# First-layer bias moved from a matmul to ScalarE's activation, and the high/low split to VectorE, in a graph-attention layer

### What is the reference?

```python
h = relu(layernorm(x))
xp = (h @ W).reshape(n, H, HD)                 # H = 8 heads
e = leaky_relu(a_src[src] + a_dst[dst], 0.2)   # edges and self loops
alpha = softmax of e over the edges of each dst
out = segment_sum(alpha * xp[src], dst) + bias
r = out + h
hn = (r - mean(r)) / sqrt(var(r) + 1e-5) * ln_g + ln_b
y = x + relu(hn @ W1 + b1) @ W2 + b2
```

### What was edited?

ScalarE's relu takes the bias as a column per half of the outputs and writes float32 to a new buffer `up`. VectorE casts `up` to the high part and subtracts that from `up` for the low part. The bias matmuls go, and TensorE may write the bank again when ScalarE has read it. In the set-up the bias row of the first layer becomes a column, `b1e`.

```diff
@@ set-up
-                nc.vector.tensor_tensor(row_f[:, 1], pb[:, 0, 0:D], row_f[:, 1], ALU.add).then_inc(folded, 1)
+                nc.vector.tensor_tensor(b1e[:], pb[:, :, 0], b1col[:], ALU.add)
@@ last stage
+            up = sb("up", [P, 2, KC, CH], F32, st)
+            up_made = sem("up_made", st)
@@ last stage, VectorE
                     if u.live:
                         j = u.slot(2)
+                        if u.after(2):
+                            dve.wait_ge(times_w2, 2 * (u.n - 1))
+                        for c in range(KC):
+                            dve.wait_ge(up_made, 2 * u.n + c + 1)
+                            nc.vector.tensor_copy(uT[0][:, j, c], up[:, j, c]).then_inc(uT_high, 1)
                         for c in range(KC):
                             dve.wait_ge(uT_high, 2 * u.n + c + 1)
-                            if u.after(2) and c == 0:
-                                dve.wait_ge(times_w2, 2 * (u.n - 1))
-                            nc.vector.scalar_tensor_tensor(uT[1][:, j, c], p2[:, c], 0.0, uT[0][:, j, c].bitcast(F32), ALU.max, ALU.subtract).then_inc(uT_low, 1)
+                            nc.vector.tensor_tensor(uT[1][:, j, c], up[:, j, c], uT[0][:, j, c].bitcast(F32), ALU.subtract).then_inc(uT_low, 1)
@@ last stage, ScalarE
                         if u.after(2):
                             act.wait_ge(uT_low, 2 * (u.n - 1))
-                            act.wait_ge(times_w2, 2 * (u.n - 1))
                         for c in range(KC):
                             act.wait_ge(times_w1, 2 * u.n + c + 1)
-                            nc.scalar.activation(uT[0][:, j, c], p2[:, c], ACT.Relu).then_inc(uT_high, 1)
+                            nc.scalar.activation(up[:, j, c], p2[:, c], ACT.Relu, bias=b1e[:, c:c + 1]).then_inc(up_made, 1)
@@ last stage, TensorE
                         if m.after(1):
-                            pe.wait_ge(uT_low, 2 * m.n)
+                            pe.wait_ge(up_made, 2 * m.n)
                         for o_ in range(KC):
                             for n, (d, e) in enumerate(THREE):
                                 for c in range(KC):
-                                    nc.tensor.matmul(p2[:, o_], w1p[e][:, c, o_ * P:(o_ + 1) * P], nT[d][:, j, c],
-                                                     start=(n == 0 and c == 0), stop=False)
-                            nc.tensor.matmul(p2[:, o_], b1_rows[:, o_ * P:(o_ + 1) * P], ones_rows[:], start=False, stop=True).then_inc(times_w1, 1)
+                                    ins = nc.tensor.matmul(p2[:, o_], w1p[e][:, c, o_ * P:(o_ + 1) * P], nT[d][:, j, c],
+                                                           start=(n == 0 and c == 0), stop=(n == 2 and c == KC - 1))
+                            ins.then_inc(times_w1, 1)
```

More of the change, by code:

```diff
@@ L117, in gat_kernel @@
         w2p = [sb(f"w2p{k}", [P, KC, D], F32R) for k in range(2)]
-        b1_rows = sb("b1_rows", [P, D], F32R)
+        b1e = sb("b1e", [P, KC])
         bias_rows = sb("bias_rows", [P, D], F32R)
@@ L144, in gat_kernel @@
             lbcol = sb("lbcol", [P, KC], F32, st)
[L145 to L148, removed]
+            b1col = sb("b1col", [P, KC], F32, st)
+            row_f = sb("row_f", [P, D], F32, st)
+            row_high = sb("row_high", [P, D], F32R, st)
+            row_low = sb("row_low", [P, D], F32, st)
+            row_part = sb("row_part", [P, D], F32, st)
             ones_f = sb("ones_f", [P, CH], F32, st)
@@ L169, in _ @@
                 by_row = "(c p) n -> p c n"
-                for k, v in enumerate((bias, b1)):
-                    sp.dma_start(row_f[:, k], v.rearrange("(a n) -> a n", a=1).broadcast_to([P, D])).then_inc(loaded, 16)
+                sp.dma_start(row_f[:], bias.rearrange("(a n) -> a n", a=1).broadcast_to([P, D])).then_inc(loaded, 16)
                 sp.dma_start(wf[:], w.rearrange(by_row, p=P)).then_inc(loaded, 16)
@@ L177, in _ @@
                 sp.dma_start(b2b[:], b2.rearrange("(a n) -> a n", a=1).broadcast_to([P, D])).then_inc(loaded, 16)
-                for col, v in ((gcol, ln_g), (lbcol, ln_b)):
+                for col, v in ((gcol, ln_g), (lbcol, ln_b), (b1col, b1)):
                     for c in range(KC):
@@ L216, in _ @@
             def _(dve):
-                dve.wait_ge(loaded, 16 * 12)
+                dve.wait_ge(loaded, 16 * 13)
                 for c in range(KC):
@@ L244, in _ @@
                 dve.wait_ge(turned0, 1)
-                nc.vector.tensor_tensor(row_f[:, 1], pb[:, 0, 0:D], row_f[:, 1], ALU.add).then_inc(folded, 1)
+                nc.vector.tensor_tensor(b1e[:], pb[:, :, 0], b1col[:], ALU.add)
+                nc.vector.tensor_copy(row_high[:], row_f[:]).then_inc(folded, 1)
                 dve.wait_ge(folded, 6)
-                nc.vector.tensor_copy(row_high[:], row_f[:]).then_inc(folded, 1)
-                dve.wait_ge(folded, 7)
                 nc.vector.tensor_tensor(row_low[:], row_f[:], row_high[:].bitcast(F32), ALU.subtract)
                 nc.vector.tensor_scalar(row_part[:], row_high[:].bitcast(F32), ident[:, 0:1], None, ALU.mult).then_inc(folded, 1)
-                dve.wait_ge(folded, 8)
-                for k, rows_of in enumerate((bias_rows, b1_rows)):
-                    nc.vector.scalar_tensor_tensor(rows_of[:], row_low[:, k], ident[:, 1:2], row_part[:, k], ALU.mult, ALU.add)
+                dve.wait_ge(folded, 7)
+                nc.vector.scalar_tensor_tensor(bias_rows[:], row_low[:], ident[:, 1:2], row_part[:], ALU.mult, ALU.add)
             @block.scalar
@@ L262, in _ @@
             def _(pe):
[L263 to L266, removed]
+                pe.wait_ge(loaded, 16 * 13)
+                for o in range(KC):
+                    for c in range(KC):
+                        ins = nc.tensor.matmul(pb[:, o, 0:1], w1f[:, c, o * P:(o + 1) * P], lbcol[:, c:c + 1],
+                                               start=(c == 0), stop=(c == KC - 1))
                 ins.then_inc(turned0, 1)
```

### What does the profiler show before the change?

How to read it: one execution, slowest core, us unless ns; L and a number is a source line. 1 busy time by engine, 2 the same in 40 slices (tenths; PEclk the granted TensorE clock), 3 DMA queues, 4 the chain that set the end, 5 groups by cost and what they waited for, 6 DMA issues and landing times. The chain is left out here.

```text
span 3696.8 us, 82948 instructions
## 1 busy us (share of the span) xinstructions
PE 3239.9 (88%) x20502; PEld 2807.3 (76%) x20572; DVE 2644.8 (72%) x8373; ACT 2301.4 (62%) x5441; POOL 2455.7 (66%) x2667
## 2 busy tenths in 40 slices
PE   6999999999577777777777775799999999999999
PEld 6999999999354555555555453699999999999998
DVE  7888888888455555555555554877777777777776
ACT  6999999999222222222222222888888888888885
POOL 3555555555565555655555553988888888888884
PEclk9999999999788777788787876899999999999999
DMA  6999999999422222222222222666666666666663
GB/s 237 378 379 379 379 380 379 380 378 372 138 78 82 73 77 78 77 81 76 78 76 77 80 73 80 218 229 230 225 230 227 226 231 224 227 229 224 229 230 115
DMA packets 295864, 754.02 MB, mean 204 GB/s; under 512 B 36791, under 2 KB 138805, under 8 KB 295733
## 3 DMA queue, kind: packets, MB, share of 16 engines
q1 hardware_dynamic: 261236, 669.95, 50.6%
q0 software_dynamic: 34496, 82.74, 7.9%
HBM read 384.59 MB, written 367.97 MB: 204 GB/s over the span
## 5 line engine op out<-in xcount | busy, mean ns | idle before, releaser
L525 PE MATMUL p<-wx,hT 128*128 128x272 f32 x4704 | 712.5, 293 | 0.0
L525 PEld LDWEIGHTS p<-wx,hT 128*128 128x128 f32 x4704 | 635.5, 189 | 0.0
L1097 PE MATMUL p<-nT,w1p 128*128 128x512 f32 x2352 | 610.6, 395 | 6.9 <-DVE uT L961 6.9
L1085 PE MATMUL p<-w2p,uT 128*128 128x256 f32 x4704 | 598.0, 283 | 0.9 <-DVE y L991 0.9
L1085 PEld LDWEIGHTS p<-w2p,uT 128*128 128x128 f32 x4704 | 563.2, 189 | 1.2 <-issue 1.1
L1014 POOL TENSOR_TENSOR r<-hs_,msg 128x1024 f32<-128x1024 f32 x196 | 472.0, 2408 | 94.6 <-issue 58.4
L1097 PEld LDWEIGHTS p<-nT,w1p 128*128 128x128 f32 x2352 | 429.2, 188 | 92.9 <-issue 7.1
L701 ACT ACTIVATE stt<-pS 128x8 f32<-128x8 f32 x196 | 34.7, 177 | 727.8 <-DVE stt L804 720.4
L459 POOL TENSOR_TENSOR norm<-ven,half 128x4 f32<-128x4 f32 x196 | 203.3, 1037 | 416.5 <-issue 374.6
L1017 POOL TENSOR_TENSOR xb<-xs_,b2b 128x1024 f32<-128x1024 f32 x196 | 469.9, 2398 | 0.0
L646 POOL DMA_INDIRECT state_rows<-new,taken_r x196 | 198.0, 1010 | 366.6 <-DVE weight L843 201.3
(11 more groups left out here) (147 smaller groups left out, 7054.5 us busy)
## 6 DMA issues: line engine op xcount, KB each, us to landing
xp_rows<-ev SPq DMA_DIRECT2D x196, 544.0 KB, 4.4
state_rows<-es SPq DMA_DIRECT2D x196, 544.0 KB, 5.5
xs<-in_x SPq DMA_DIRECT2D x196, 512.0 KB, 6.2
xs_<-in_x SPq DMA_DIRECT2D x196, 512.0 KB, 3.3
msg<-state_rows SPq DMA_DIRECT2D x196, 512.0 KB, 5.5
out<-y SPq DMA_DIRECT2D x196, 512.0 KB, 4.4
mask_rows<-mk SPq DMA_DIRECT2D x49, 384.0 KB, 2.9
mks<-mask_rows SPq DMA_DIRECT2D x49, 384.0 KB, 3.4
```

Of the source, the lines that this page charges most:

```text
L525: nc.tensor.matmul(p1[:, q, 0:DX], hT[d][:, j, c, q * P:(q + 1) * P], wx[e][:, c], start=(n == 0 and c == 0), stop=False)
L1085: ins = nc.tensor.matmul(p3[:, q // 2, (q % 2) * D:(q % 2 + 1) * D], uT[d][:, j, c, q * P:(q + 1) * P], w2p[e][:, c], start=(n == 0 and c ...
L1097: nc.tensor.matmul(p2[:, o_], w1p[e][:, c, o_ * P:(o_ + 1) * P], nT[d][:, j, c], start=(n == 0 and c == 0), stop=False)
```

### How long did it take before?

| | before |
|---|---|
| median of 3 runs | 3699.02 us (3696.59 to 3701.26) |
| profiled execution: time, span | 3698.67 us, 3696.8 us |
| TensorE, whole span | 3239.9 us busy (88%) |
| 2700 to 3100 us: TensorE (granted clock 1.00) | 400.00 us busy |
| the same stretch: VectorE | 318.56 us busy |
| the same stretch: ScalarE | 346.08 us busy |
| the same stretch: GpSimd | 356.03 us busy |

### Faster or slower?

Slower: a run takes 7.5% more time than it did.

The kernel takes 3976.4 us (3975.6 to 3978.3, 4 runs) against 3700.1 us before: 7.5% slower, ratio 1.0747 (95% interval 1.0729 to 1.0766). Nothing is lost ahead of the last stage. From the first to the last of the 196 tiles' statistics on VectorE, a tile takes (3932.7 - 2299.9) / 195 = 8.37 us; before it took (3650.6 - 2306.3) / 195 = 6.89 us.

A forecast was written before the change was run, and what follows sets the result against it. The prediction took VectorE's new operations and GpSimd's additions, excluding each other, as the last stage's bound: 7.04 + 1.2 = 8.2 us a tile against 6.9, over 196 tiles 3699 + 255 = 3954 us; it said 3940 us, range 3740 to 4130 us.

The forecast's parts named there:

- TensorE sets the pace before, and the bias matmuls are worth 0.46 us a tile: Last stage: TensorE always busy, 6.90 us a tile; without two bias matmuls of 0.23 us each, 6.44 us.
- VectorE's own work would rise to 6.35 us a tile, which still fits: Last stage, VectorE: 5.49 - 1.38 + 2.24 = 6.35 us busy a tile, by itself under TensorE's 6.44 us.
- VectorE's operations are held by GpSimd's additions: Last stage: VectorE operations with both inputs in SBUF wait while GpSimd adds, as one lasting 2.31 us instead of 0.15.
- Both casts and subtractions are held: Last stage, VectorE: subtractions (0.69 us) have the held form; casts (0.43 us) expected to be held, or hold GpSimd, too.
- GpSimd's two additions and VectorE's new operations go strictly in turn, 4.8 + 2.24 = 7.04 us, and half an addition of further hold, 1.2 us, makes 8.2 us a tile: Last stage: 7.04 us a tile exclusive, VectorE's other work held 1.2 us more; 8.2 us a tile, an estimate.
- TensorE would have gaps, and its granted clock may fall: Last stage: TensorE, busy throughout before, would get gaps, and its granted clock might fall; no size given.
- The other side: Last stage: VectorE's operations slip between GpSimd's additions, TensorE bounds at 6.44 us a tile, 3609 us; chance of faster 0.14.

The follow-up runs named there:

- the run made to cut it: The kernel after, with VectorE's aggregation of the statistics moved in front of the casts, same instructions on every engine: 4047.0 us, ratio 1.0944.

### Why was the prediction right, and where its sum was not?

The main cause: VectorE's new operations read only SBUF, and the first cast of each tile is held while one of GpSimd's additions runs, the one that adds the second bias to the input (`xb`). A tile of the last stage takes 8.37 us in place of 6.89 us. Its two casts take 2 x 1.467 = 2.93 us, where the same form took 0.428 us each in the set-up: 2.08 us of hold a tile. With the casts and subtractions reading the bank instead (ScalarE writes bias and relu back into it, and TensorE waits for the subtractions again), the kernel took 3675 us in place of 3976 us, though VectorE's casts read more slowly from there.

- *TensorE sets the pace before, and the bias matmuls are worth 0.46 us a tile.* Right: with them alone left out the kernel took 3613 us, 87.5 us less than before; 3609 us had been named for it. None of this gain shows in the change. With the split on VectorE alone and the matmuls kept, a tile took 8.37 us, the same as with both halves, since TensorE has no part in the loop that sets the period.
- *VectorE's own work would rise to 6.35 us a tile, which still fits.* Right in kind, 0.36 us too much: it is busy 383.65 us in 400 / 8.41 = 47.6 tiles, 8.07 us, of which 2.08 us is hold, so 5.99 us. The sum added the means of single instructions, but instructions that follow each other overlap in the trace: two subtractions take 1.28 us, not 2 x 0.69 us.
- *VectorE's operations are held by GpSimd's additions.* Right for `xb`. In all 48 tiles from 2700 to 3100 us the first cast started 0.09 to 0.24 us after `xb` and ended 0.28 to 0.29 us after it. The other addition, `r`, holds none of the new operations in the change. Halving `xb` took 1.11 us off it and 216.8 us off the kernel, 1.11 us a tile, although GpSimd had been idle for a quarter of the stage.
- *Both casts and subtractions are held.* Only half seen: in the change the subtractions take 0.68 us, unheld, since GpSimd by then waits for VectorE's aggregation. With the casts written in a form that isn't held, the subtractions were held instead (2.15 us for two), and the kernel took 3856 us.
- *GpSimd's two additions and VectorE's new operations go strictly in turn, 4.8 + 2.24 = 7.04 us, and half an addition of further hold, 1.2 us, makes 8.2 us a tile.* This is the step that failed, though its total came near the 8.41 us of the stretch from 2700 to 3100 us. What the trace shows is a closed loop of 8.40 us, in which the casts, the subtractions, the aggregation, GpSimd's small operations, `r`, `xb` and again the casts wait for one another. It holds 4.74 us of additions and 1.76 us of casts and subtractions past the hold, 6.50 us in place of 7.04 us, and 1.90 us of aggregation and small operations, which the sum had not named, where it had 1.2 us of hold. That the two errors nearly cancel is luck. GpSimd stands idle for 2.0 us in each turn. The loop is a reading of the trace: the run made to cut it got slower by another hold, and VectorE, with 5.99 us of its own work, 2.08 us of hold and 0.34 us of wait, is nearly full as well.
- *TensorE would have gaps, and its granted clock may fall.* The gaps came, the fall did not: the clock was 1.00 from 2700 to 3100 us, with TensorE 80% busy.
- *The other side: 3609 us, with VectorE's operations slipping between the additions.* It did not happen. Moving the aggregation in front of the casts did not help them slip either: the kernel took 4047 us, with most of the hold moved to the four-element operation `nmn`, which took 2.19 us in the mean in place of 0.15 us. In the change `xb` is ahead of the casts by 0.24 us at most; no run put the casts ahead of it, so what that order would take is open.

The Trainium skill, page "SBUF — State Buffer", section "Who interferes with whom", says that a VectorE instruction with two SBUF inputs contends with a GpSimd instruction that reads SBUF, that copies and casts may use both port pairs and then contend too, and that one with at most one SBUF input outside those modes does not. The traces agree, but for the four-element case in the last section: the first cast from SBUF was held for 2.06 us (2.47 us against 0.41 us for the second), the subtractions for 0.87 us once they met the addition, and the one-input maximum and the cast from the bank were not held (0.68 and 0.69 us).

### What carries over to other kernels?

Before moving an operand from a bank to SBUF on VectorE, look at what GpSimd does in that stretch: here the cheaper cast (0.43 us, against 0.69 us from the bank) took 2.47 us when it came just behind a GpSimd addition of 2.41 us. With the bias on ScalarE and the split still read from the bank the kernel took 3675 us, 0.7% less than before; leaving the bias matmuls out alone gave 2.3%. In the trace such a hold is a duration, not an idle time: compare an instruction's mean with the same form elsewhere, and its end with the end of a GpSimd instruction. An engine's low busy share is no proof that it doesn't bound: GpSimd was idle for 25% of the stage, and the 1.11 us taken off one of its instructions came back in full.

### What did the runs show of the hardware that was not expected?

- The hold doesn't cover the whole recorded length of every GpSimd instruction that reads SBUF: in the change VectorE's `nmn` with two SBUF inputs ran in 0.14 us at 2903.22 us, inside GpSimd's four-element power `rsn`, recorded from 2902.65 to 2903.69 us. The Trainium skill, page "SBUF — State Buffer", section "SBUF: two separate sides", says that whichever of two such instructions starts first gets the port pair for the whole instruction; against the recorded length of this one the measurement differs.
- The hold works both ways: with the casts written as maxima, GpSimd's eight-element copy took 0.65 us beside the held subtraction, and 0.20 us in the kernel before.
- ScalarE's relu from the bank to `up` took 0.670 us with the bias column, and 0.577 us without it in the run with the split on VectorE alone.
- With the aggregation in front of the casts TensorE's granted clock from 2700 to 3100 us was 0.92 in the mean, at 334.53 us busy of 400, though the change had 1.00 at 319.14 us; part of that stretch therefore ran at the lower level, 1.2 GHz. TensorE's wait in a tile was about 2.0 us in some tiles there and 0.6 us in the others, 1.4 us in the mean, and about 1.7 us in every tile of the change. What tells the two apart was not tried.
